# Second cross-attention's first keys: reciprocal roots spread by TensorE instead of by DMA, first batch's queries ahead

### What is the reference?

```python
def _L1_xattn_ref(x, context, Wq, Wk, Wv):
    DIM, NHEADS = 256, 32
    HEAD_DIM = DIM // NHEADS            # 8
    def _rmsnorm(t):
        return t * jax.lax.rsqrt(jnp.mean(t * t, axis=-1, keepdims=True) + 1e-6)
    q = x @ Wq.T
    k_raw, v_raw = context @ Wk.T, context @ Wv.T
    ...                                  # split into 32 heads of 8
    q = _rmsnorm(q)
    k = _rmsnorm(k)
    scores = jnp.einsum('bhnd,bhmd->bhnm', q, k) * HEAD_DIM ** (-0.5)
    attn = jax.nn.softmax(scores, axis=-1)
    out = jnp.einsum('bhnm,bhmd->bhnd', attn, v)
    return out.transpose(0, 2, 1, 3).reshape(b, n, NHEADS * HEAD_DIM)

x = x + _L0_xattn_ref(_layernorm(x), ctx_2048, mask, ...)
x = x + _L0_attn_ref(_layernorm(x), ...)
x = x + _L0_ffn_ref(_layernorm(x), ...)
x = x + _L1_xattn_ref(_layernorm(x), ctx_2048, Wq, Wk, Wv)
x = x + _L1_attn_ref(_layernorm(x), ...)
x = x + _L1_ffn_ref(_layernorm(x), ...)
```

### What was edited?

The first chunk's squares are averaged with the 128x128 matrix `mean8`, whose product has each head's mean on all its 8 rows, into banks 2 and 3; ScalarE takes the reciprocal root of all 128x1024 of them into `r1` directly, and the first chunk has no spreading DMAs and no `r1_heads`. The queries' squares and copies go by halves. The query means are taken in two parts, the 64 columns of the first batch (into bank 2) and the other 448, with logarithm and exponential of their own; the second chunk's two key projections stand before and behind them. The second chunk's squares and means follow behind the first scores, and its logarithm and exponential behind the first exponentials.

```diff
--- before.py
+++ after.py
@@ -547,8 +547,7 @@
 
                     w = chunk_width(j) // 2
                     sp.wait_ge(r1_ready, b * NCH + j + 1)
-                    if not (isinstance(b, int) and b * NCH + j == 0):
-                        sp.wait_ge(k1_normed, b * NCH + j)
+                    sp.wait_ge(k1_normed, b * NCH + j)
                     for m in range(DC):
                         for k in range(2):
                             q = 32 * (2 * m + k)
@@ -558,7 +557,6 @@
 
                 for j in range(NCH):
                     load(0, j)
-                spread(0, 0)
                 spread(0, 1)
                 for b in range(B - 1):
                     for j in range(NCH):
@@ -907,6 +905,12 @@
                                        ctxc[j][:, :, c, :], start=(c == 0), stop=(c == DC - 1), skip_group_check=True)
                 mm.then_inc(k1_projected, 1)
 
+            def mean_first():
+                pe.wait_ge(k1_squared, 1)
+                for m in range(DC):
+                    mm = pe.matmul(bank[2 + m], const("mean8"), sq1[:, m, :], start=True, stop=True)
+                mm.then_inc(k1_meaned, 1)
+
             def mean_squares(b, j):
                 w = chunk_width(j) // 2
                 pe.wait_ge(k1_squared, b * NCH + j + 1)
@@ -942,7 +946,7 @@
                     for c in range(DC):
                         mm = pe.matmul(bank[4 + m], w1[:, 0, c, m * P:(m + 1) * P], xnT[:, c, :],
                                        start=(c == 0), stop=(c == DC - 1))
-                mm.then_inc(q1_projected, 1)
+                    mm.then_inc(q1_projected, 1)
 
                 def scores(b, t, u):
                     j = chunk_of(t)
@@ -1018,15 +1022,20 @@
                             pe.wait_ge(v1_copied, b * KT + 6)
                             fold_batch(b)
 
+                project_keys(0, 1, 0)
+                pe.wait_ge(q1_squared, 2)
+                pe.wait_ge(r1_ln, 1)
                 for m in range(DC):
-                    project_keys(0, 1, m)
-                pe.wait_ge(q1_squared, 1)
+                    mm = pe.matmul(bank[2][:, m * S:(m + 1) * S], const("mean8"), q1sq[:, m, 0:S], start=True, stop=True)
+                mm.then_inc(q1_meaned, 1)
                 for m in range(DC):
-                    mm = pe.matmul(bank[6 + m], const("mean8"), q1sq[:, m, :], start=True, stop=True)
+                    mm = pe.matmul(bank[6 + m][:, S:T], const("mean8"), q1sq[:, m, S:T], start=True, stop=True)
                 mm.then_inc(q1_meaned, 1)
+                project_keys(0, 1, 1)
+                pe.wait_ge(v1_ones, 1)
+                pe.wait_ge(q1_ln, 2)
+                scores(0, 0, 0)
                 mean_squares(0, 1)
-                pe.wait_ge(v1_ones, 1)
-                scores(0, 0, 0)
                 for b in range(B):
                     batch(b, b % 2, b + 1 < B)
                 pe.wait_ge(acc1_copied, B + 1)
@@ -1157,7 +1166,7 @@
                 l0_ffn()
             if 4 in stages:
                 l1_xattn_ahead()
-                layernorm(4, lambda: mean_squares(0, 0))
+                layernorm(4, mean_first)
                 l1_xattn()
             if 5 in stages:
                 layernorm(5)
@@ -1293,9 +1302,9 @@
             def norm(b, j):
                 n, w = b * NCH + j, chunk_width(j) // 2
                 act.wait_ge(k1_meaned, n + 1)
-                if not (isinstance(n, int) and n == 0):
-                    act.wait_ge(r1_spread, n * 64)
-                act.activation(r1_heads[:, 0:w], bank[2 if isinstance(n, int) and n == 0 else 0][:, 0:w], ACT.Ln, bias=eps[:, 1:2]).then_inc(r1_ln, 1)
+                if not (isinstance(n, int) and n == 1):
+                    act.wait_ge(r1_spread, (n - 1) * 64)
+                act.activation(r1_heads[:, 0:w], bank[0][:, 0:w], ACT.Ln, bias=eps[:, 1:2]).then_inc(r1_ln, 1)
                 act.wait_ge(r1_ln, n + 1)
                 act.activation(r1_heads[:, 0:w], r1_heads[:, 0:w], ACT.Exp, scale=-0.5).then_inc(r1_ready, 1)
 
@@ -1337,19 +1346,24 @@
                             if step == 2:
                                 norm(b2, j2)
 
-                norm(0, 0)
-                act.wait_ge(q1_projected, 1)
+                act.wait_ge(k1_meaned, 1)
+                act.activation(r1[:], pair[1].rearrange("p (m q) -> p m q", m=DC), ACT.Ln, bias=eps[:, 1:2]).then_inc(r1_ln, 1)
+                act.wait_ge(r1_ln, 1)
+                act.activation(r1[:], r1[:], ACT.Exp, scale=-0.5).then_inc(r1_ready, 1)
                 for m in range(DC):
-                    e = act.activation(q1sq[:, m, :], bank[4 + m], ACT.Square)
-                e.then_inc(q1_squared, 1)
-                square(0, 1)
+                    act.wait_ge(q1_projected, m + 1)
+                    act.activation(q1sq[:, m, :], bank[4 + m], ACT.Square).then_inc(q1_squared, 1)
                 act.wait_ge(q1_meaned, 1)
-                act.activation(q1r[:], pair[3].rearrange("p (m q) -> p m q", m=DC), ACT.Ln, bias=eps[:, 1:2]).then_inc(q1_ln, 1)
+                act.activation(q1r[:, :, 0:S], bank[2][:, 0:DC * S].rearrange("p (m q) -> p m q", m=DC), ACT.Ln, bias=eps[:, 1:2]).then_inc(q1_ln, 1)
                 act.wait_ge(q1_ln, 1)
                 act.activation(q1r[:, :, 0:S], q1r[:, :, 0:S], ACT.Exp, scale=-0.5).then_inc(q1_r, 1)
+                act.wait_ge(q1_meaned, 2)
+                act.activation(q1r[:, :, S:], pair[3].rearrange("p (m q) -> p m q", m=DC)[:, :, S:], ACT.Ln, bias=eps[:, 1:2]).then_inc(q1_ln, 1)
+                act.wait_ge(q1_ln, 2)
                 act.activation(q1r[:, :, S:], q1r[:, :, S:], ACT.Exp, scale=-0.5).then_inc(q1_r, 1)
+                square(0, 1)
+                exp(0, 0)
                 norm(0, 1)
-                exp(0, 0)
                 for b in range(B):
                     batch(b, b + 1 < B)
 
@@ -1683,7 +1697,10 @@
 
                     n, w = b * NCH + j, chunk_width(j)
                     v.wait_ge(k1_copied, 2 * n + 2)
-                    v.wait_ge(r1_spread, (n + 1) * 64)
+                    if isinstance(n, int) and n == 0:
+                        v.wait_ge(r1_ready, 1)
+                    else:
+                        v.wait_ge(r1_spread, n * 64)
                     if scored_before is not None:
                         v.wait_ge(s1_scored, scored_before)
                     v.tensor_tensor(k1n[j % 2][:, :, 0:w], k1f[j % 2][:, :, 0:w], r1[:, :, 0:w], ALU.mult).then_inc(k1_normed, 1)
@@ -1729,16 +1746,16 @@
                     v.tensor_copy(acc1, bank[3]).then_inc(acc1_copied, 1)
 
                 norm_k(0, 0)
-                v.wait_ge(q1_squared, 1)
                 for m in range(DC):
-                    ins = v.tensor_copy(q1T[:, m, :], bank[4 + m])
-                ins.then_inc(q1_copied, 1)
-                for m in range(DC):
-                    copy_k(0, 1, m)
-                v.wait_ge(q1_copied, 1)
-                for k, own in enumerate((slice(0, S), slice(S, T))):
-                    v.wait_ge(q1_r, k + 1)
-                    v.tensor_tensor(q1T[:, :, own], q1T[:, :, own], q1r[:, :, own], ALU.mult).then_inc(q1_normed, 1)
+                    v.wait_ge(q1_squared, m + 1)
+                    v.tensor_copy(q1T[:, m, :], bank[4 + m]).then_inc(q1_copied, 1)
+                copy_k(0, 1, 0)
+                v.wait_ge(q1_copied, 2)
+                v.wait_ge(q1_r, 1)
+                v.tensor_tensor(q1T[:, :, 0:S], q1T[:, :, 0:S], q1r[:, :, 0:S], ALU.mult).then_inc(q1_normed, 1)
+                copy_k(0, 1, 1)
+                v.wait_ge(q1_r, 2)
+                v.tensor_tensor(q1T[:, :, S:], q1T[:, :, S:], q1r[:, :, S:], ALU.mult).then_inc(q1_normed, 1)
                 for b in range(B):
                     batch(b, b + 1 < B)
                 norm_batch(B)
```

### What did one profiled run look like?

One profiled execution on the slowest core, in us unless ns is written; L12 is line 12 of the kernel. 1 busy time (PEld: TensorE's weight loads), 2 busy tenths in 40 slices (PEclk: granted clock), 3 DMA queues, 4 the chain that ended last, 5 costly groups with the idle time before them and its releaser, 6 DMA issues.

```text
span 976.7 us, 27999 instructions
## 1 busy us (share of the span) xinstructions
PE 902.9 (92%) x11588; PEld 604.6 (62%) x11588; DVE 404.9 (41%) x902; ACT 442.6 (45%) x822; POOL 34.5 (4%) x56
## 2 busy tenths in 40 slices
PE   6899987999999799699999999999999996769997
PEld 4778874776677454366656666656666664555554
DVE  3676664544454544323323232323232322544444
ACT  2777771322232113366555656555565664432110
POOL 0111100000000000000000000000000000300000
PEclk9999997999999799799999999999999998798999
DMA  3222240111130041223233331323332313001321
GB/s 120 63 65 62 64 134 2 44 43 67 62 92 0 1 124 37 51 43 74 63 72 72 71 73 39 77 64 77 67 78 50 71 21 106 1 1 36 94 64 38
DMA packets 57658, 58.16 MB, mean 60 GB/s; under 512 B 13156, under 2 KB 53604, under 8 KB 56420
## 3 DMA queue, kind: packets, MB, share of 16 engines
q1 hardware_dynamic: 57572, 56.87, 22.6%
HBM read 41.81 MB, written 0.52 MB: 43 GB/s over the span
## 4 chain that ended last, share of the span: by engine, by line
PE 84%; ACT 5%; DVE 4%; DMA 3%; issue 2%; SPq 1%; DVEq 0%; POOL 0%; POOLq 0%
PE banks L959 11%; PE banks L906 9%; PE banks L827 9%; PE banks L927 8%; PE banks L974 8%; PE banks L773 6%; PE banks L834 5%; PE banks L810 3%; PE banks L791 3%; ACT wa L1322 3%; PE banks L725 2%; PE banks L669 2%; PE banks L678 2%; DMA qaT<-r_heads 2%; PE banks L803 2%
## 5 line engine op out<-in xcount | busy, mean ns | idle before, releaser
L1322 ACT ACTIVATE wa<-banks 128x1024 f32<-128x1024 f32 x192 | 186.1, 1021 | 135.6 <-PE banks L959 135.2
L959 PE MATMUL banks<-q1bd,k1n 32*128 32x256 f32 (+1 forms) x1664 | 120.6, 404 | 10.6 <-ACT wa L1322 6.0
L927 PE MATMUL banks<-w,big 128*32 128x256 f32 x1664 | 109.7, 383 | 0.0
L906 PE MATMUL banks<-big,w 128*32 128x384 f32 (+1 forms) x1024 | 103.5, 524 | 0.0
L974 PE MATMUL banks<-wa,big 128*32 128x128 f32 x3072 | 101.5, 273 | 0.0
L974 PEld LDWEIGHTS banks<-wa,big 128*32 128x32 f32 x3072 | 87.5, 110 | 15.3 <-issue 1.0
L959 PEld LDWEIGHTS banks<-q1bd,k1n 32*128 32x128 f32 (+1 forms) x1664 | 74.9, 182 | 35.2 <-ACT wa L1322 14.1
L827 PE MATMUL banks<-xnT,wgu 128*128 128x512 f32 (+1 forms) x200 | 91.9, 614 | 0.0
L927 PEld LDWEIGHTS banks<-w,big 128*32 128x32 f32 x1664 | 50.2, 110 | 59.1 <-issue 39.6
L1694 DVE COPY big<-banks 128x256 f32<-128x256 f32 x100 | 42.4, 424 | 101.8 <-PE banks L927 101.1
L827 PEld LDWEIGHTS banks<-xnT,wgu 128*128 128x128 f32 (+1 forms) x200 | 37.6, 189 | 46.1 <-issue 45.5
(11 more groups left out here) (250 smaller groups left out, 1229.4 us busy)
## 6 DMA issues: line engine op xcount, KB each, us to landing
big<-in_ctxT SPq DMA_DIRECT2D x24, 384.0 KB, 4.6
qaT<-r_heads SPq DMA_DIRECT2D x96, 96.0 KB, 3.0
wa<-in_wa SPq DMA_DIRECT2D x8, 1024.0 KB, 5.0
wgu<-in_gu SPq DMA_DIRECT2D x17, 256.0 KB, 2.7
big<-in_ctxT SPq DMA_DIRECT2D x8, 512.0 KB, 4.2
qaT<-r_heads SPq DMA_DIRECT2D x32, 128.0 KB, 3.9
ctx_k<-in_ctxT SPq DMA_DIRECT2D x27, 128.0 KB, 2.0
ctx_v<-in_ctxT SPq DMA_DIRECT2D x26, 128.0 KB, 2.0
```

The costliest lines, as they stand in the source:

```text
L906: mm = pe.matmul(key_bank(n, m)[own, 0:w], w1[:, 1, c, m * P + q * QR:m * P + (q + 1) * QR], ctxc[j][:, :, c, :], start=(c == 0), stop=(c ...
L927: mm = pe.matmul(value_bank(b, t)[own], ctxc[j][:, t - CHUNK[j], c, own], w1[:, 2, c, :], start=(c == 0), stop=(c == DC - 1), skip_group_c ...
L959: mm = pe.matmul(bank[4 + q][0:keys, m * 256:(m + 1) * 256], k1n[j % 2][own, m, o:o + keys], q1bd[u][own, m, :, :].rearrange("p h q -> p ( ...
L1322: act.activation(p1_half(t, m)[0:keys, :], pair[2 + m][0:keys, :], ACT.Exp, scale=HD1 ** -0.5).then_inc(p1_ready, 1)
```

### How long did it take before?

| | |
|---|---|
| time, median of 3 runs | 982.38 us (981.01 to 982.81) |
| profiled execution, its time | 978.53 us |
| span of the profile | 976.7 us |
| mean granted TensorE clock | 0.965 |
| TensorE matmuls busy | 902.9 us (92%) |
| ScalarE busy, VectorE busy | 442.6 us (45%), 404.9 us (41%) |
| matmuls of the first chunk's means (L916) | start at 385.48 us, 0.64 us |
| first scores of the second cross-attention (L959) | start at 400.79 us |

### Faster or slower?

Faster: a run takes 0.85% less time than it did.

| | before | after |
|---|---|---|
| median time | 982.38 us (979.02 to 988.81, 17 executions) | 973.74 us (971.59 to 981.86, 17 executions) |
| ratio, 95% interval | | 0.9915 [0.9896, 0.9934] |
| profiled execution: span, mean granted clock | 976.7 us, 0.965 | 971.3 us, 0.968 |

The account below looks back on a forecast made before the run. The prediction took a chain of short dependent steps before the second cross-attention's first scores, not TensorE's work, as the bound. Terms: 5.2 + 2.7 - 0.5 = 7.4 us saved, giving 975.0 us, between 972.5 and 979.0.

Parts of the forecast that it names:

- A chain of short dependent steps bounds the first scores: Second cross-attention, before its batch loop: dependent steps, not TensorE's work, bound the first scores; VectorE waits 7.46 us for four DMAs.
- The first scores start 4.8 us earlier: Start of the second cross-attention's batch loop: banks free by 395.9, so scores start near 396.0 instead of 400.79, 4.8 us earlier.
- the first exponentials end 5.2 us earlier: ScalarE behind the first scores: its 1.94 us of exponentials end near 399.7 instead of 404.9, 5.2 us earlier.
- The full clock comes back: TensorE behind the first exponentials: full clock (2.4 GHz) instead of 0.57 granted in 11.2 us, worth 2.7 us more.
- TensorE has almost no gap ahead of the scores: TensorE just ahead of the first scores: almost no gap left, so the full clock is expected.
- The late spread of the second chunk: Second chunk's spread starts only behind the first exponentials and may hold VectorE in tile 1, costing about 0.5 us.

### Why was the prediction right, and where its terms were off?

The prediction was 975.0 us, faster by 7.4; the kernel took 973.74, faster by 8.64. The main cause of the gain is the stretch between the layer norm and the batch loop of the second cross-attention. From the first layer-norm transpose to the exponentials of the fifth key tile (the begin) it took 37.37 us before and 28.84 us after (28.83 in a second profile), 8.53 us less, with the rest of the batch loop unchanged (393.7 and 393.4 us). Two things make up these 8.53 us. With the old order and the DMAs kept, and seven matmuls of unused work set into TensorE's idle times, the full clock held and the begin took 33.73 us: 3.64 us are what the clock cost in the kernel before. The other 4.89 us, from 33.73 to 28.84, are the shorter chain of steps, both at the full clock.

1. **A chain of short dependent steps bounds the first scores, and the spreading DMAs are a part of it.** Right. VectorE had waited 7.46 us for the DMAs; after, its product waits 3.60 us for ScalarE and starts 3.85 us earlier. With the DMAs alone taken out, the begin was 3.2 us shorter; with the new order alone, and the DMAs kept, 2.9 us shorter.

2. **The first scores start 4.8 us earlier, the first exponentials end 5.2 us earlier.** Terms somewhat too small. The first scores started 5.15 us earlier. The second scores, which wait for the exponentials, started 5.86 us earlier (14.63 instead of 20.49 us behind the first transpose). The prediction let ScalarE begin the exponentials 13.3 us behind the first transpose; they began at 12.66. A part of the 5.86 us is clock as well: before, the exponentials waited for the first scores at the half clock and began 2.17 us behind their start, after, 1.48 us.

3. **The full clock comes back and is worth 2.7 us behind the first exponentials.** Right in size for that stretch: the five groups of matmuls from the second scores up to the third ones took 4.90 us after, 7.57 before (the scores gave 0.94 of the difference, the key projection 1.29, the value projection 0.44). In the whole begin the clock was worth more, the 3.64 us above. That TensorE's idle time is what costs the clock was tested alone: with the old order kept and those seven unused matmuls set into the idle times, the granted clock in the begin went from 0.82 to 1.00 and the begin from 37.37 to 33.73 us, while the first scores started as late as before (16.30 and 16.33 us). The Trainium skill, "TensorE: Matmul & The Clock Gate", section "What's actually happening", says that the clock is gated down to 1.2 GHz by default and let up to 2.4 GHz by activity. The traces agree in that the same scores take 2.09 us at a granted 0.50 and 1.15 at 1.00.

4. **TensorE has almost no gap ahead of the first scores, so the clock stays full.** This step was incomplete, and that it came out was in part luck. The gap behind the scores matters as much. With the old order and only five unused matmuls, all ahead of the first scores, those scores ran at the full clock (1.15 us), yet behind the open 2.08 us for the first exponentials the next scores took 2.09 us. With two more unused matmuls in that wait, and nothing else changed, they took 1.15. The prediction had not named this wait as a condition. In the kernel after, the second chunk's means happen to lie in it and leave 0.48 and 1.29 us. With these means put back ahead of the first scores, and ScalarE's logarithm and exponential for them ahead of the first exponentials, the wait was one piece of 2.08 us again and the next scores took 2.09 us. That move was worth 3.25 us of begin: 1.86 us because the second scores start later (at 16.49 instead of 14.63 us) and 1.39 us because the five groups of matmuls from there on take 6.29 instead of 4.90 us at the lower clock. It also opened 1.55 us of idle time ahead of the first scores, so it isn't shown that splitting the wait alone keeps the clock.

5. **The late spread of the second chunk costs 0.5 us.** Wrong: it cost nothing. VectorE waited 0.70 us for the DMAs ahead of the product of the second chunk, but from the second scores to the end of the begin the kernel after took 14.21 us, exactly what the old order took at the full clock, where this spread is issued earlier.

6. **The two halves don't add up, since the clock comes back behind the second scores only with both.** The DMAs alone 3.2 us and the order alone 2.9 us make 6.1; together they gave 8.5. Up to the second scores they do add up: 3.16 us with the DMAs alone taken out, 2.62 with the order alone, 5.86 with both. From there to the end of the begin it took 16.88 us before, 16.87 and 16.57 with one half, 14.21 with both. Alone, each left an idle time of 2.77 or 3.38 us ahead of the first scores and a granted clock in the begin of 0.90 or 0.85.

Not settled: with the five unused matmuls the kernel was 0.32% slower (985.87 against 982.43 us) although its begin was 2.1 us shorter. The profiled execution spent the difference in the self-attention stage far behind (53.5 us against 43.6). This stage took 45.2 and 53.5 us in two profiles of one and the same kernel, so the profile is no proof that these matmuls cause it, and whether the begin's length shifts the odds wasn't tried.

### To carry to other kernels

Where a prologue has a chain of short steps between engines, add up the idle times of TensorE on both sides of the first dense work, and place small independent matmuls into the waits rather than ahead of them: here 0.53 us of matmuls, moved behind the first scores together with the ScalarE steps that follow them, were worth 3.25 us. Let a small matmul with a block matrix do a spread over partitions that sits on such a chain, though it writes 128x1024 elements instead of 128x256: 1.2 us more of TensorE and 1.3 us more of ScalarE brought VectorE's wait from 7.46 to 3.60 us, and this alone was worth 3.2 us. Measure such a change by the length of its stretch in the trace, since another stage may vary by more than the gain.

### What did the runs show of the hardware that I had not expected?

A shorter wait can cost the clock where a longer one just before it did not. With the DMAs taken out the first scores ran at the full clock behind 2.77 us of idle time and the second ones at the half clock behind 2.08 us. The length of a single gap therefore doesn't tell whether the clock will fall behind it. Filling the 2.08 us alone, in the old order with the other idle times already mostly filled, kept the full clock.

The self-attention stage took 43.6 to 53.5 us in eight profiles, with the same instructions, the granted clock 0.60 in a long one and 0.85 in a short one. The Trainium skill, "TensorE: Matmul & The Clock Gate", section "What's actually happening", says that the gate's observation runs free of the kernel, so that the point of change varies between executions. That fits two profiles of one kernel with 45.20 us at 0.80 and 53.45 us at 0.60, and would be a reason for the spread between executions here; no run tested it.
